# A four-layer graph network: edges handled in pairs of 512-edge chunks, 391 chunks instead of 392, and fewer vector instructions in the blocks between layers 1 and 2

## The chip, the cores and the metric

The kernel runs on one core of a Trainium2 chip. The metric is the time of one execution on the device in microseconds (us), the median of several runs. The engines are named as in the profile: PE (TensorE, matrix products), DVE (VectorE), ACT (ScalarE), POOL (GpSimd) and SP (SyncE, which here only starts DMAs). On-chip memory is SBUF, and PSUM is the small memory that PE writes its results to.

## The reference

12,500 nodes with 48 features each, 200,000 edges that are sorted by their target `dst`, and four residual layers, all in fp32. Each layer normalizes the node features and looks up the rows `h[src]` along the edges; layers 0 and 3 look up `h[dst]` too.

```python
h = relu(layernorm(x))                               # before every layer
# layer 0: two products per edge, summed over the edges of a node
msg = relu(concat([h[dst], h[src], edge_attr_32]) @ W1 + b1) @ W2 + b2
x = x + segment_sum(msg, dst)
# layer 1: softmax of edge_weight1 over the edges of a node
x = x + elu(segment_sum(h[src] * a[:, None], dst))
# layer 2: maximum over the edges of a node
e = (h[dst] - h[src]) @ theta_w.T + theta_b + (h @ phi_w.T + phi_b)[src]
x = x + where(has_edges, segment_max(e, dst), 0)
# layer 3: three products per edge, mean over the edges of a node
m = relu(relu(concat([h[src], h[dst], edge_attr_16]) @ W1 + b1) @ W2 + b2) @ W3 + b3
x = x + h + segment_sum(m, dst) / max(count, 1)
```

## The kernel before

Edges go through the core in chunks of 512 (`CHUNK`), 392 in a layer, with four edges of a chunk on each of 128 partitions (`TJ` is 4). The engines work side by side and every one executes its own list of instructions strictly in order; semaphores tie the lists together. All loops are unrolled, and the order on an engine is written out by the list `stages`: in step c each stage works on the chunk that lies its lag behind, so `(2, scan)` is the scan of chunk c-2.

**Gathers.** Rows of the node table come into the ring `G` of eight chunk slots by indirect DMAs that POOL issues, one for each of the four columns of a chunk (the line `pool.indirect_dma_start(rows[:, slot, j, 0:widths[l]], ...)`, L582). Each takes 128 rows whose numbers POOL reads from an index tile in SBUF. Before chunk n can be fetched, the slot of chunk n-8 must be read out.

**Layers 0 and 3.** PE transposes a chunk into the PSUM tile `pT` (`transpose_rows`, L823); ACT copies the source half to `K` (`copy_src`), and DVE spreads the target rows over a node's edges by a scan along the chunk (`spread_dst`, L1033), in which a mask of zeros and ones says where a new node begins. PE multiplies (`layer_1`, L835; in layer 3 `layer_2`, L842, too), ACT applies relu, DVE sums over the edges by a second scan (`scan`, L1045) whose data are in PSUM:

```python
data = (pH1 if l == 0 else pH2)[c.slot % 2][:, :]
dve.tensor_tensor_scan(S[:, c.slot % 4, :], mask_of(c, slice(0, P)), data, ...)
```

PE turns the sums back into rows (`make_rows`, L854), ACT copies them to `O`, and SP stores them to the DRAM table `prefix`.

**Layers 1 and 2.** These need no product per edge: DVE transposes 32x32 blocks (`turn_in`, `turn_out`) and scans four streams of edges at once (`scan_streams`). In every second chunk one of the four columns isn't gathered but picked by PE: DVE marks (`mark_nodes`) the wanted group of 14 nodes in one-hot matrices, PE multiplies these with the node rows in SBUF in 14 products (`sum_picks`, L800), and DVE selects the row within the group (`pick`).

**Between the layers.** POOL fetches from `prefix` the rows that hold each node's sums (L596), in 14 blocks of 7 x 128 nodes, two blocks in flight in `R`; DVE forms the new `x` block by block, `layernorm` and `finish_norm` make the next `h`, and SP stores it as the next layer's table. Between layers 1 and 2, ACT computes an exponential in each block and PE multiplies the finished `h` blocks (`multiply_h`). Ahead of layers 0 and 3 POOL also scatters rows of `h` to `first_rows` (L545).

Of the kernel before, what the change touches and what calls it, by code (L numbers as in the profile page):

```python
# [45 lines left out]
PICK_GROUPS = 7  # L46
PICK_SLOTS = (1, 3, 5, 7)
PICK_COLUMN = TJ - 1
PICK_AHEAD = 5
PICK_RING = 4  # L50
# [22 lines left out]
def pipeline(eng, stages, turns, loop_turns=None):  # L73

    loop_turns = turns if loop_turns is None else loop_turns
    for k in range(RING):
        for lag, stage in stages:
            if k >= lag:  # L80
                stage(Chunk(0, k - lag))
    if loop_turns > 1:
        with eng.Fori(1, loop_turns) as turn:
            for k in range(RING):
                for lag, stage in stages:
                    stage(Chunk(turn, k - lag))
    for turn in range(max(loop_turns, 1), turns):
        for k in range(RING):
            for lag, stage in stages:
                stage(Chunk(turn, k - lag))  # L90
    for k in range(max(lag for lag, _ in stages)):
        for lag, stage in stages:
            if k < lag:
                stage(Chunk(turns, k - lag))


def build(nc, x_in, src_in, dst_in, dst_prev_in, ea0_in, ea3_in, bound_in, w_in,
# [14 lines left out]
    STREAM = E // QUADS  # L112
    GROUPS = E // GROUP
    TURNS = GROUPS // 2
    NCH = E // CHUNK
    NQ = B // NODE_BLOCKS
    HID = L0_W1.shape[1]
    NP = picks_before(NCH)
    SPAN = B // PICK_GROUPS
    HALF_SPAN = SPAN // 2  # L120
    ZERO_STEP = next(k for k in (7, 6, 5, 3, 2, 1) if EC // 16 % k == 0)
    assert B % NODE_BLOCKS == 0 and GROUPS % 2 == 0 and NCH % RING == 0
    assert B % (2 * PICK_GROUPS) == 0 and NP * SPAN <= 2 * EC
    assert (B + 1) % SEARCH_STEP == 0 and NQ <= 2 * STEPS - 2

# [4 lines left out]
    prefix = [dram(f"prefix{l}", (E, row_width[l]), f32) for l in range(4)]  # L130
# [9 lines left out]
    with ctx:  # L140
# [3 lines left out]
        def sem(name):  # L144
# [8 lines left out]
        empty = sb("empty", [P, B])  # L153
# [57 lines left out]
        pick_x, pick_s = (block_spare[:, i * 2 * NP:(i + 1) * 2 * NP].rearrange("p (a i) -> p a i", a=2) for i in range(2))  # L211
# [9 lines left out]
        onehot = K[:, :, :].rearrange("p a n -> p (a n)")[:, 0:PICK_RING * PICK_GROUPS * P]\  # L221
            .rearrange("p (r g n) -> p r g n", r=PICK_RING, g=PICK_GROUPS)
        chosen_rows = H1[:, :, :].rearrange("p a n -> p (a n)")
        S = sb("S", [P, 4, CHUNK])
        O = sb("O", [P, RING, TJ * WIDE])
        mask_f = sb("mask_f", [P, RING // 2, 2 * CHUNK])
        mask_h = mask_f[:, :, :].bitcast(bf16)
        ex = sb("ex", [P, NCH, TJ])
# [6 lines left out]
        pT = [ctx.enter_context(nc.psum_tensor(f"pT{i}", [P, CHUNK], f32)) for i in range(2)]  # L235
# [6 lines left out]
        pick_sum = [pRows, pOdd]  # L242
        pQ = [pO, [pH1[1], pH2[1]]]
        PAIRED = ((0, 4), (4, NODE_BLOCKS))
        carried = pH1[0][:, 0:(QUADS - 1) * WIDE].rearrange("p (a w) -> p a w", w=WIDE)
# [72 lines left out]
        first_in = per_pair("first_in")  # L318
        mask_in = per_pair("mask_in")
        ea_in = {l: per_pair(f"ea_in{l}_") for l in MLP}  # L320
# [5 lines left out]
        turned_in = per_layer("turned_in", STREAMED)  # L326
        onehot_made = per_layer("onehot_made", STREAMED)
        pick_summed = per_layer("pick_summed", STREAMED)
        pick_chosen = per_layer("pick_chosen", STREAMED)
        picked = per_layer("picked", STREAMED)  # L330
# [10 lines left out]
        rows_stored = per_pair("rows_stored")  # L341
# [3 lines left out]
        def gathers_of(l, slot):  # L345

            return [j for j in range(TJ) if not (l in STREAMED and slot in PICK_SLOTS and j == PICK_COLUMN)]

        def gathered_by(l, c):

            before_l = sum(TURNS * len(gathers_of(k, c.slot)) for k in range(l))
            return 16 * (before_l + (c.turn + 1) * len(gathers_of(l, c.slot)))
# [28 lines left out]
        def _(sp):  # L381
# [25 lines left out]
            for l in range(4):  # L407
# [6 lines left out]
                def load_masks(c, l=l):  # L414

                    if c.slot % CH:
                        return
                    half = c.slot // CH
                    if not (c.fixed and c.n < RING):
                        sp.wait_ge(scanned[l], 2 * (c.n - CH))  # L420
                    mrow = decay_row if l == 1 else restart_row
                    cols = CH * QUAD * TJ
                    for a in range(QUADS):
                        qs = slice(a * QUAD, (a + 1) * QUAD)
                        mdst = mask_f[qs, 2 * half, 0:cols] if l == 1 else mask_h[qs, 2 * half, 0:cols]
                        edges = bass.ds(c.n * (QUAD * TJ) + a * STREAM, cols)
                        sp.dma_start(mdst, mrow[edges].rearrange("(o n) -> o n", o=1).to_broadcast([QUAD, cols]))\
                          .then_inc(stream_mask_in[half], 16)

                def load_pick_rows(n, l=l):  # L430

                    if n >= NCH:
                        return
                    half = n // CH % 2
                    first, stop = picks_before(n), picks_before(n + CH)
                    if n >= 2 * CH:
                        sp.wait_ge(onehot_made[l], picks_before(n - CH))
                    sp.dma_start(mask_f[:, 2 * half, CHUNK:CHUNK + (stop - first) * P],
                                 pick_row[first * P:stop * P].rearrange("(o n) -> o n", o=1)
                                 .to_broadcast([P, (stop - first) * P])).then_inc(pick_row_in[half], 16)  # L440

                def load_streams(c, l=l):

                    if c.slot % CH == 0:
                        load_pick_rows(c.n + CH)
                    load_masks(c)

                def load(c, l=l):

                    if not c.at_pair_start:  # L450
                        return
                    first_turn = c.fixed and c.n < RING
                    done = c.n - (RING - 2)
                    pair = slice(c.slot, c.slot + 2)
                    edges = bass.ds(c.n * CHUNK, 2 * CHUNK)
                    if l in MLP:
                        if not first_turn:
                            sp.wait_ge(transposed[l], done)
                        for i in range(2):
                            sp.dma_start(G[:, c.slot + i, :, 64:112],  # L460
                                         first_view[bass.ds(c.n + i, 1), :, :, :].rearrange("o p j d -> (o p) j d"))\
                              .then_inc(first_in[c.pair], 16)
                        if not first_turn:
                            sp.wait_ge(hidden1[l], done)
# [6 lines left out]
                    if not first_turn:  # L471
                        sp.wait_ge(scanned[l], done)
# [4 lines left out]
                def store(c, l=l, rows_view=rows_view):  # L477

                    if c.at_pair_start:
                        return  # L480
# [5 lines left out]
                if l == 1:  # L486
                    sp.wait_ge(pick_stored, 16)
                    sp.wait_ge(scanned[0], NCH)
# [797 lines left out]
```

## Time and profile before

| what | value |
| --- | --- |
| median of 3 runs | 8394.19 us (8393.05 to 8394.46) |
| time of the profiled execution | 8392.82 us |
| span of its instructions | 8391.0 us, so 1.8 us lie around it |
| POOL busy | 6238.3 us, 74% |
| PE busy | 6596.8 us, 79%, mean granted clock 0.855 |
| DVE busy | 4872.0 us, 58% |
| ACT busy | 2076.8 us, 25% |
| chain that ended last | POOL 20% and "issue" 7% of the span |

Busy shares of the whole span mix four layers with different work. Issuing instructions aren't counted as busy, so an engine that issues without a break can show well under 100%. A row of a timeline gives the start, the length, the engine, the line, the operation, its output and inputs with their shapes, and in brackets the engine's idle time before it and what ended that.

### The profile page before, as it was taken

The page shows a single profiled execution, that of the slowest core. Times are in us where ns is not written, and L with a number is a line of the kernel's source. Part 1 is how long each engine was busy: PE and PEld are TensorE (multiplying, and loading weights), DVE is VectorE, ACT ScalarE, POOL GpSimd, SP SyncE. Part 2 cuts the span into 40 slices and gives each one's busy share as a digit, 9 for nine tenths or more (in the row PEclk, how much of TensorE's full clock was granted, in tenths as well). Part 3 has the DMA queues.
Part 4 walks back from the last instruction along what each step waited for, and adds up shares of the span by engine and source line. Part 5 has one row for each costly group of instructions (what it writes and reads, how often), then busy time and mean ns, then how long its engine had stood idle before and what let it go on. Part 6 is the DMA issues. An engine that isn't in the chain of part 4 may idle for free. (4 is left out here: it accounts for less than half of the span.)

```text
span 8391.0 us, 78917 instructions
## 1 busy us (share of the span) xinstructions
PE 6596.8 (79%) x22904; PEld 4532.3 (54%) x22904; DVE 4872.0 (58%) x7063; ACT 2076.8 (25%) x4698; POOL 6238.3 (74%) x6577
## 2 busy tenths in 40 slices
PE   0388878887749999999669999999508888989883
PEld 0266666665526555555446556555306666666662
DVE  5255555555457767767676666666645555555553
ACT  4133333333212222222220000000004444444441
POOL 6777777777677777777767777777777777777776
PEclk9966666667679999999879999999859888888896
DMA  8344444444423333333223332333214444444442
GB/s 296 76 99 99 98 99 100 100 98 100 83 52 74 74 73 73 73 73 73 60 52 66 66 65 66 66 65 65 53 41 90 91 94 92 93 93 93 93 92 45
DMA packets 1036650, 703.90 MB, mean 84 GB/s; under 512 B 598898, under 2 KB 943844, under 8 KB 1036100
## 3 DMA queue, kind: packets, MB, share of 16 engines
q1 hardware_dynamic: 808400, 481.97, 21.6%
q0 software_dynamic: 211728, 174.66, 15.7%
q10 hardware_dynamic: 16100, 42.23, 1.3%
q8 instruction: 194, 3.18, 0.2%
q14 instruction: 228, 1.87, 0.1%
HBM read 460.42 MB, written 237.79 MB: 83 GB/s over the span
## 5 line engine op out<-in xcount | busy, mean ns | idle before, releaser
L582 POOL DMA_INDIRECT G<-table,idx x3136 | 2967.3, 946 | 964.3 <-issue 954.4
L582 POOL DMA_INDIRECT G<-table,e_dst x2744 | 2589.2, 944 | 871.0 <-issue 829.4
L1033 DVE TENSOR_TENSOR_SCAN K<-mask_f,K,pT 48x512 f32<-48x512 bf16 x784 | 1008.2, 1286 | 1992.8 <-PE pT L823 1840.1
L854 PEld LDWEIGHTS pRows<-w,S 128*128 128x128 f32 x6272 | 1600.7, 327 | 522.3 <-issue 471.9
L823 PE MATMUL pT<-ident,G 128*112 128x128 f32 x3136 | 650.0, 344 | 1208.6 <-DMA G<-table,idx 860.0
L854 PE MATMUL pRows<-w,S 128*128 128x48 f32 x6272 | 1458.7, 388 | 0.4 <-DVE S L1045 0.4
L823 PEld LDWEIGHTS pT<-ident,G 128*112 128x112 f32 x3136 | 439.3, 167 | 1564.1 <-DMA G<-table,idx 1115.3
L800 PE MATMUL pRows<-h,K 128*128 128x343 f32 x2744 | 818.1, 454 | 169.4 <-DVE K L1068 144.4
L1103 DVE STREAM_TRANSPOSE pT<-G 128x256 f32<-128x256 f32 x784 | 359.3, 458 | 968.6 <-DMA G<-table,e_dst 490.2
L800 PE MATMUL pOdd<-h,K 128*128 128x343 f32 x2744 | 815.8, 453 | 43.7 <-DVE H L1083 43.5
L800 PE MATMUL pOdd<-e_all,K 128*128 128x336 f32 x2744 | 797.8, 448 | 64.3 <-DVE H L1083 64.1
L800 PE MATMUL pRows<-e_all,K 128*128 128x336 f32 x2744 | 800.6, 450 | 43.2 <-DVE H L1083 37.1
L800 PEld LDWEIGHTS pRows<-h,K 128*128 128x128 f32 x2744 | 513.9, 190 | 471.0 <-issue 178.0
L720 ACT ACTIVATE G<-G,ex 128x49 f32<-128x49 f32 x1568 | 398.1, 326 | 1320.2 <-DMA G<-table,e_dst 1269.0
L800 PEld LDWEIGHTS pOdd<-e_all,K 128*128 128x128 f32 x2744 | 514.2, 190 | 346.1 <-DVE K L1068 107.1
L693 ACT ACTIVATE K<-pT 48x512 f32<-48x512 f32 x784 | 461.3, 588 | 963.0 <-PE pT L823 941.5
L800 PEld LDWEIGHTS pOdd<-h,K 128*128 128x128 f32 x2744 | 512.8, 189 | 344.2 <-DVE K L1068 79.6
L800 PEld LDWEIGHTS pRows<-e_all,K 128*128 128x128 f32 x2744 | 515.7, 190 | 325.9 <-DVE K L1068 74.6
L1122 DVE TENSOR_TENSOR_SCAN S<-mask_f,S,pT 128x128 f32<-128x128 f32 (+1 forms) x1568 | 634.8, 444 | 0.5
L835 PE MATMUL pOdd<-K,w 128*128 128x512 f32 (+1 forms) x784 | 566.6, 814 | 0.0
L835 PE MATMUL pEven<-K,w 128*128 128x512 f32 (+1 forms) x784 | 558.4, 803 | 1.5 <-ACT K L693 1.5
L608 ACT ACTIVATE ns<-ns,eps 128x7 f32<-128x7 f32 x56 | 16.1, 299 | 2141.1 <-DVE ns L895 2111.9
(166 smaller groups left out, 6051.9 us busy)
## 6 DMA issues: line engine op xcount, KB each, us to landing
mask_f<-same_row SPq DMA_DIRECT2D x392, 256.0 KB
prefix<-O SPq DMA_DIRECT2D x392, 256.0 KB
G<-first_rows SPq DMA_DIRECT2D x784, 96.0 KB, 3.0
prefix<-O SPq DMA_DIRECT2D x392, 192.0 KB
G<-table,idx POOLq DMA_INDIRECT x3136
G<-table,e_dst POOLq DMA_INDIRECT x2744
first_rows<-zeros ACTq DMA_DIRECT2D x14, 2688.0 KB, 10.9
K<-in_ea_dram SPq DMA_DIRECT2D x588, 64.0 KB
```

The source lines that it names most:

```text
L582: pool.indirect_dma_start(rows[:, slot, j, 0:widths[l]], None, table[l], bass.IndirectOffsetOnAxis(ap=at[:, n, j:j + 1], axis=0))\
L608: act.activation(ns[:, q % 2, 2, :], ns[:, q % 2, 1, :], ACT.Sqrt, bias=eps[:, :], scale=1.0 / D)\
L693: act.activation(K[0:D, c.slot, :], pT[c.slot % 2][0:D, :], ACT.Copy).then_inc(src_copied[l], 1)
L720: last = act.activation(g, g, ACT.Copy, scale=ex[:, c.n, j:j + 1])
L800: last = pe.matmul(pick_sum[i % 2][:, k, 0:HALF_SPAN * widths[l]], onehot[:, i % PICK_RING, g, :], node_rows[:, first:first + HALF_SPAN, : ...
L823: last = pe.transpose(o[0:rows_T, :, j], G[:, c.slot, j, 0:rows_T], ident[:, :])
L835: pe.matmul(pH1[c.slot % 2][:, :], w[0:k, :], K[0:k, c.slot, :], start=True, stop=True)\
L854: last = pe.matmul(o, s[:, :, j], (w2_0 if l == 0 else w3_3)[:, :], start=True, stop=True)
L1033: dve.tensor_tensor_scan(K[r, c.slot, :], mask_of(c, r), pT[c.slot % 2][r, :], K[r, (c.slot - 1) % RING, CHUNK - 1:CHUNK], ALU.mult, ALU.add)\
L1103: dve.transpose(by_half(pT[c.slot % 2][:, 0:W4]), by_row(G4[:, c.slot, :, :].rearrange("p j w -> p (j w)")))\
L1122: dve.tensor_tensor_scan(S[:, c.slot % 4, half], mask, pT[c.slot % 2][:, half], S[:, (c.slot - 1) % 4, half.stop - 1:half.stop], op0, op1)\
```

## The change

The unit of work becomes the pair of chunks in all layers ("duo" in the code). There are 391 chunks (200,192 edges) in place of 392 (200,704), so 196 pairs, and the last pair is a single chunk.

- **Layers 0 and 3:** one ACT or DVE instruction handles 1,024 edges instead of 512, PE does both chunks one after the other, and semaphores count pairs. `pT` is one tile of two chunks, no longer two tiles in turns. In layer 3 both PSUM tiles hold one pair, so `relu_2` writes to the SBUF tile `S`, and `scan` reads `S` and writes `S` in place. Layer 3's `make_rows` and `scan` stand one step later and `layer_2` one lag later.
- **Loads and stores** go by four chunks ("half") instead of two.
- **Gathers:** POOL waits for slots once in two chunks. The 392nd chunk has none; layer 2 gathers the four picked columns of its first eight chunks too.
- **Picks:** groups of 10 nodes instead of 14, so 10 products of up to 490 columns instead of 14 of 343, two picks side by side; DVE's part of a pick comes once in four chunks.
- **Between the layers:** `layernorm` is four instructions instead of five. Between layers 1 and 2 two more go, and `finish_norm` of the block before is moved to where DVE waits for the exponential.

```diff
@@ gathers, order of steps
+def in_steps(stages, count):
+    for step in range(count + max(lag for lag, _ in stages)):
+        for lag, stage in stages:
+            if lag <= step < count + lag:
+                stage(step - lag)
...
+            picked = l in STREAMED and n % RING in PICK_SLOTS and n // CH >= FIRST_SET[l]
+            return [j for j in range(TJ) if not (picked and j == PICK_COLUMN)]
...
-                    if n >= RING:
-                        pool.wait_ge((transposed if l in MLP else turned_in)[l], n - (RING - 1))
+                    if n >= RING and n % 2 == 0:
+                        pool.wait_ge((transposed if l in MLP else scanned)[l], (n - RING) // 2 + 1)
@@ ACT, layer 3
-                def relu_2(c, l=l):
-                    act.wait_ge(hidden2[l], c.n + 1)
-                    bank = pH2[c.slot % 2]
-                    act.activation(bank[:, :], bank[:, :], ACT.Relu, bias=b2_3[:, :]).then_inc(relu2[l], 1)
+                def relu_2(d, l=l):
+
+                    act.wait_ge(hidden2[l], d + 1)
+                    if d >= 1:
+                        act.wait_ge(scanned[l], d)
+                    if d >= 2:
+                        act.wait_ge(rows_made[l], d - 1)
+                    w = columns_of(d)
+                    act.activation(S_duo[:, d % 2, 0:w], pH1_duo[1][:, 0:w], ACT.Relu, bias=b2_3[:, :]).then_inc(relu2[l], 1)
@@ PE, order in layers 0 and 3
-                stages = {0: [(0, transpose_rows), (1, layer_1), (3, make_rows)],
-                          3: [(0, transpose_rows), (1, layer_1), (3, make_rows), (1, layer_2)]}[l]
-                pipeline(pe, stages, TURNS, 1)
+                in_steps({0: [(3, make_rows), (0, transpose_rows), (1, layer_1)],
+                          3: [(4, make_rows), (0, transpose_rows), (1, layer_1), (2, layer_2)]}[l], DUOS)
@@ DVE
-                link(dve.tensor_scalar(ns[:, s, 0, :], ns[:, s, 0, :], 1.0 / D, None, ALU.mult))
-                link(dve.tensor_tensor(u[:, s, :, :], x[:, bs, :], over_features(ns[:, s, 0, :]), ALU.subtract))
+                link(dve.scalar_tensor_tensor(u[:, s, :, :], over_features(ns[:, s, 0, :]), -1.0 / D, x[:, bs, :],
+                                              ALU.mult, ALU.add))
...
-                    data = (pH1 if l == 0 else pH2)[c.slot % 2][:, :]
-                    dve.tensor_tensor_scan(S[:, c.slot % 4, :], mask_of(c, slice(0, P)), data,
-                                           S[:, (c.slot - 1) % 4, CHUNK - 1:CHUNK], ALU.mult, ALU.add)\
+                    w = columns_of(d)
+                    data = pH1_duo[d % 2][:, 0:w] if l == 0 else S_duo[:, d % 2, 0:w]
+                    dve.tensor_tensor_scan(S_duo[:, d % 2, 0:w], mask_of_duo(d, slice(0, P)), data,
+                                           S_duo[:, (d - 1) % 2, 2 * CHUNK - 1:2 * CHUNK], ALU.mult, ALU.add)\
                        .then_inc(scanned[l], 1)
...
+                stages = {0: [(2, scan), (0, spread_dst)],
+                          1: [(2, turn_out), (0, place_next), (0, turn_in), (1, scan_streams), (0, choose_next)],
+                          2: [(2, turn_out), (0, place_next), (0, turn_in), (1, scan_streams), (0, choose_next)],
+                          3: [(3, scan), (0, spread_dst)]}[l]
+                in_steps(stages, DUOS)
...
-                        den = ns[:, s, 4, :]
-                        link(dve.tensor_tensor(den, R[:, s, :, D], filled[:, bs], ALU.mult))
-                        link(dve.tensor_tensor(den, den, empty[:, bs], ALU.add))
-                        link(dve.reciprocal(ns[:, s, 5, :], den))
+                        link(dve.reciprocal(ns[:, s, 5, :], R[:, s, :, D]))
...
                         dve.tensor_scalar(u2[:, s, :, :], u[:, s, :, :], 0.0, None, ALU.min).then_inc(elu_arg, 1)
+                        if q:
+                            finish_norm(v, q - 1)
                         dve.wait_ge(elu_exp, q + 1)
```

What stands on DVE at the start of layer 3, before; the first two rows end the last block of `h`, and `mask_f` is the buffer that also holds the masks:

```order
L901 RECIPROCAL ns<-ns 128x7
L902 SCALAR_TENSOR_TENSOR h<-u,ns 128x7x48
L1033 SCALAR_TENSOR_TENSOR K<-mask_f,K,pT0 48x512
L1033 SCALAR_TENSOR_TENSOR K<-mask_f,K,pT1 48x512
L1033 SCALAR_TENSOR_TENSOR K<-mask_f,K,pT0 48x512
L1045 SCALAR_TENSOR_TENSOR S<-mask_f,S,pEven 128x512
L1033 SCALAR_TENSOR_TENSOR K<-mask_f,K,pT1 48x512
L1045 SCALAR_TENSOR_TENSOR S<-mask_f,S,pOdd 128x512
```

And the same place now:

```order
L952 RECIPROCAL ns<-ns 128x7
L953 SCALAR_TENSOR_TENSOR h<-u,ns 128x7x48
L1092 SCALAR_TENSOR_TENSOR K<-mask_f,K,pT 48x1024 x3
L1105 SCALAR_TENSOR_TENSOR S<-mask_f,S 128x1024
L1092 SCALAR_TENSOR_TENSOR K<-mask_f,K,pT 48x1024
```

The second scan has lost its PSUM input (`pEven`, `pOdd`): all its inputs, and its output, are in SBUF now.

What stands on PE at the end of layer 3, from the last chunk's transposes on, before:

```order
L823 MATMUL pT1<-ident,G 112x128 x4
L835 MATMUL pEven<-K,w1_3 128x512
L854 MATMUL pRows<-w3_3,S 128x48 x4
L842 MATMUL pEven<-H1,w2_3 128x512
L835 MATMUL pOdd<-K,w1_3 128x512
L854 MATMUL pRows<-w3_3,S 128x48 x4
L842 MATMUL pOdd<-H1,w2_3 128x512
L854 MATMUL pRows<-w3_3,S 128x48 x8
```

And now, from the same transposes on:

```order
L864 MATMUL pT<-ident,G 112x128 x4
L882 MATMUL pEven<-K,w1_3 128x512 x2
L892 MATMUL pOdd<-H1,w2_3 128x512 x2
L906 MATMUL pRows<-w3_3,S 128x48 x8
L882 MATMUL pEven<-K,w1_3 128x512
L892 MATMUL pOdd<-H1,w2_3 128x512 x2
L906 MATMUL pRows<-w3_3,S 128x48 x8
L892 MATMUL pOdd<-H1,w2_3 128x512
L906 MATMUL pRows<-w3_3,S 128x48 x12
```

Behind the last transposes there were 4 wide products and 16 of the 48-column ones; now there are 8 and 28.

What stands on DVE in the middle of a block between layers 1 and 2, before:

```order
L1201 TENSOR_TENSOR ns<-R,filled 128x7
L1202 TENSOR_TENSOR ns<-ns,empty 128x7
L1203 RECIPROCAL ns<-ns 128x7
L1204 TENSOR_TENSOR ns<-ns,filled 128x7
L1205 TENSOR_TENSOR u<-R,ns 128x336
L1206 TENSOR_SCALAR u<-u 128x336
L1208 SCALAR_TENSOR_TENSOR u<-u 128x336
L1210 SCALAR_TENSOR_TENSOR x<-u,x 128x336
L891 TENSOR_REDUCE ns<-x 128x7
L892 TENSOR_SCALAR ns<-ns 128x7
L893 TENSOR_TENSOR u<-x,ns 128x336
```

And now:

```order
L1281 RECIPROCAL ns<-R 128x7
L1282 TENSOR_TENSOR ns<-ns,filled 128x7
L1283 TENSOR_TENSOR u<-R,ns 128x336
L1284 TENSOR_SCALAR u<-u 128x336
L952 RECIPROCAL ns<-ns 128x7
L953 SCALAR_TENSOR_TENSOR h<-u,ns 128x7x48
L1288 SCALAR_TENSOR_TENSOR u<-u 128x336
L1290 SCALAR_TENSOR_TENSOR x<-u,x 128x336
L942 TENSOR_REDUCE ns<-x 128x7
L943 SCALAR_TENSOR_TENSOR u<-ns,x 128x336
```

Three small instructions are gone, and the two of `finish_norm` (L952, L953) have come in ahead of the instruction that waits for ACT (L1288).

## Rows read from the trace of the kernel before

**Rows 1.** The page, busy time: us, share of the span, instructions.

```profile
PE 6596.8 (79%) x22904; PEld 4532.3 (54%) x22904; DVE 4872.0 (58%) x7063; ACT 2076.8 (25%) x4698; POOL 6238.3 (74%) x6577
```

**Rows 2.** Windows over the gathers of layers 0 to 3: busy us, instructions, granted clock.

```profile
346.40:2263.80 1917.40, 1561.77 (x5439) 1192.67 (x5437) 999.85 (x780) 616.29 (x1168) 1449.45 (x1536) 0.68 0.48 100
2419.80:4132.20 1712.40, 1629.25 (x5488) 1026.67 (x5488) 1194.65 (x2146) 397.08 (x1564) 1294.50 (x1372) 1.00 0.36 73
4302.50:6015.10 1712.60, 1594.71 (x5488) 1029.92 (x5488) 1182.92 (x2148) 0.00 (x0) 1294.68 (x1372) 0.99 0.30 65
6278.40:8235.50 1957.10, 1727.68 (x6227) 1220.19 (x6228) 1000.48 (x780) 874.39 (x1558) 1479.48 (x1568) 0.88 0.44 92
```

**Rows 3.** Groups by line on POOL: count, busy us, mean ns, idle before.

```profile
L582 POOL DMA_INDIRECT G<-table,idx x3136 | 2967.3, 946 | 964.3 <-issue 954.4 <-PE pT L823 9.9
L582 POOL DMA_INDIRECT G<-table,e_dst x2744 | 2589.2, 944 | 871.0 <-issue 829.4 <-DMA table<-e_all 25.6 <-DMA table<-h 9.6
```

**Rows 4.** Waits of POOL: us in total, times, longest.

```profile
POOL G L582 <- issue: 1783.7, 5852, 0.3
...
POOL G L582 <- DMA table<-e_all: 25.6, 1, 25.6
...
POOL R L596 <- DVE x L1210: 15.0, 11, 1.4
...
POOL G L582 <- PE pT L823: 9.9, 5, 8.7
```

**Rows 5.** Timeline of POOL ahead of layer 0, two of its gathers.

```profile
184.41 3.79 POOL L582 DMA_INDIRECT G<-table,idx  x1 [0.30 <-issue]
...
205.98 3.71 POOL L582 DMA_INDIRECT G<-table,idx  x1 [0.30 <-issue]
```

**Rows 6.** Timeline of DVE at the same two times.

```profile
184.02 3.42 DVE L995 TENSOR_TENSOR_SCAN e_all<-e_all,e_w 128x1568 f32<-128x1568 f32 x1
...
205.45 3.48 DVE L1003 TENSOR_TENSOR_SCAN e_all<-e_all,carry,e_w 128x1568 f32<-128x1568 f32 x1 [3.12 <-DMA carry<-carry_dram]
```

**Rows 7.** Timeline in layer 3, a scan and the gather that starts in it.

```profile
7003.64 1.28 DVE L1045 TENSOR_TENSOR_SCAN S<-mask_f,S,pOdd 128x512 f32<-128x512 bf16 x1
7003.69 0.94 POOL L582 DMA_INDIRECT G<-table,idx  x1 [0.30 <-issue]
```

**Rows 8.** Timeline of one block between layers 1 and 2.

```profile
4264.90 0.17 DVE L1202 TENSOR_TENSOR ns<-ns,empty 128x7 f32<-128x7 f32 x1
...
4266.96 0.51 DVE L1208 SCALAR_TENSOR_TENSOR u<-u 128x336 f32<-128x336 f32 x1 [0.55 <-ACT u L740]
...
4267.50 0.51 DVE L1210 SCALAR_TENSOR_TENSOR x<-u,x 128x336 f32<-128x336 f32 x1
...
4268.28 0.94 POOL L596 DMA_INDIRECT R<-prefix,last_row  x1 [1.42 <-DVE x L1210]
4268.58 0.17 DVE L892 TENSOR_SCALAR ns<-ns 128x7 f32<-128x7 f32 x1
...
4270.74 0.20 DVE L901 RECIPROCAL ns<-ns 128x7 f32<-128x7 f32 x1 [0.37 <-ACT ns L608]
...
4276.99 0.51 DVE L1208 SCALAR_TENSOR_TENSOR u<-u 128x336 f32<-128x336 f32 x1 [0.55 <-ACT u L740]
...
4281.44 0.51 DVE L1173 TENSOR_TENSOR pEven<-R,pEven 128x343 f32<-128x343 f32 x1
```

**Rows 9.** Timelines at the start of layer 0 and the ends of layers 0, 1 and 3.

```profile
346.39 0.98 POOL L582 DMA_INDIRECT G<-table,idx  x1 [8.69 <-PE pT L823]
...
2281.59 0.94 POOL L596 DMA_INDIRECT R<-prefix,last_edge  x1 [17.80 <-DMA prefix<-O]
...
4140.76 0.94 POOL L596 DMA_INDIRECT R<-prefix,last_row  x1 [8.51 <-DMA prefix<-O]
...
8247.79 1.09 PE L842 MATMUL pOdd<-H,w 128*128 128x512 f32 x2
...
8248.72 1.84 PE L854 MATMUL pRows<-w,S 128*128 128x48 f32 x8
...
8256.14 0.94 POOL L596 DMA_INDIRECT R<-prefix,last_edge  x1 [20.67 <-DMA prefix<-O]
```

More of the change, by code:

```diff
@@ L412, in _, with load_masks @@
                 rows_view = prefix[l].rearrange("(n p j) d -> n p (j d)", p=P, j=TJ)
-                def load_masks(c, l=l):
-                    if c.slot % CH:
+                def load_masks(half, l=l):
+                    if half >= HALVES:
                         return
[L418 to L421, printed above, removed]
+                    if half >= 2:
+                        sp.wait_ge(scanned[l], CH // 2 * (half - 1))
@@ L494, in _ @@
                 if l in STREAMED:
-                    for pair in range(PAIRS):
-                        sp.wait_ge(rows_stored[pair], 16 * TURNS * (l + 1))
+                    for half in range(2):
+                        sp.wait_ge(half_stored[half], 16 * TURNS * l)
                     for a in range(QUADS - 1):
@@ L501, in _ @@
                 if l == 0:
+                    sp.wait_ge(pick_stored, 16)
+                    sp.wait_ge(scanned[0], DUOS)
+                    for half in range(2):
+                        load_pick_rows(half, 1)
                     sp.wait_ge(ex_stored, 32)
@@ new lines, in copy_rows @@
+                def copy_rows(d, l=l):
+                    act.wait_ge(rows_made[l], d + 1)
+                    half = d // 2
+                    if d % 2 == 0 and half >= 2:
+                        act.wait_ge(rows_stored[half % 2], ((0 if l == 0 else TURNS) + half // 2) * 16)
+                    W = TJ * D
+                    count = len(chunks_of(d))
+                    slots = slice(2 * d % RING, 2 * d % RING + count)
+                    last = act.activation(O[:, slots, 0:W], pO[d % 2][:, 0:count * W].rearrange("p (a w) -> p a w", a=count),
+                                          ACT.Copy)
+                    if d % 2 == 1:
+                        last.then_inc(rows_copied[l], 1)
@@ L845, in make_rows @@
-                def make_rows(c, l=l):
-                    pe.wait_ge(scanned[l], c.n + 1)
-                    if not (c.fixed and c.n < 2):
-                        pe.wait_ge(rows_copied[l], c.n - 1)
-                    w = widths[l]
-                    s = S[:, c.slot % 4, :].rearrange("k (p j) -> k p j", j=TJ)
-                    for j in range(TJ):
-                        o = pO[c.slot % 2][:, j * w:(j + 1) * w]
-                        last = pe.matmul(o, s[:, :, j], (w2_0 if l == 0 else w3_3)[:, :], start=True, stop=True)
+                    bank = pH1_duo[d % 2 if l == 0 else 0]
@@ new lines, in make_rows @@
+                def make_rows(d, l=l):
+                    pe.wait_ge(scanned[l], d + 1)
+                    if d % 2 == 1 and d >= 3:
+                        pe.wait_ge(rows_copied[l], (d - 1) // 2)
+                    w = widths[l]
+                    for i in range(len(chunks_of(d))):
+                        s = S[:, d % 2 * 2 + i, :].rearrange("k (p j) -> k p j", j=TJ)
+                        for j in range(TJ):
+                            o = pO[d % 2][:, (i * TJ + j) * w:(i * TJ + j + 1) * w]
+                            last = pe.matmul(o, s[:, :, j], (w2_0 if l == 0 else w3_3)[:, :], start=True, stop=True)
```

632 lines of the change are left out of this document (331 added, 301 removed).

## The prediction, made before the changed kernel ran

> **What bounds the kernel now.** I read the windows over the four gather stretches first, because the busy shares of the whole span mix stages: POOL shows 74% there [rows 1], which hides that it never rests. In each stretch the windows give a length and the number of POOL's gathers [rows 2]. One divided by the other is 1917.4/1536 = 1.248 us in layer 0, 1712.4/1372 = 1.248 in layer 1, 1712.6/1372 = 1.248 in layer 2 and 1957.1/1568 = 1.248 in layer 3: the same number four times, under four different loads. Then the groups by line: a gather is 0.944 to 0.946 us busy and the idle time before it is put down to issue [rows 3]; the other 0.30 is that. The waits of POOL confirm it. Beside 1783.7 us of issue in 5,852 pieces, gathers wait 25.6 us once for a load and 9.9 us, in five pieces, for transposes, 8.7 of it at the start of layer 0 [rows 4, 9]. So inside the layers POOL never waits for a slot. The four stretches are 7299.5 us of the 8391.0; the other 1091.5 are the search ahead of layer 0, the ends of the layers and the blocks between them.
>
> The nearest follower is PE in layer 1, busy 1629 of 1712 us at a granted clock of 1.00, the 2.4 GHz level [rows 2]. DVE is 50% to 70% busy in the stretches. So handling two chunks by one DVE or ACT instruction saves work that nobody waits for. What counts is the number of gathers, what stands outside the stretches, and anything that makes one gather longer.
>
> **Fewer gathers.** One chunk fewer is four gathers fewer in layers 0 and 3, and three in layers 1 and 2, whose 392nd chunk has one column picked; layer 2 gets four back for its first eight chunks. That is -4 -3 +1 -4 = -10, at 1.248 us **-12.5**.
>
> **The start of layer 0.** The first transposes are now those of a pair, behind four loads of first rows and a mask of 2,048 columns, where there were two loads and 1,024. POOL waits 8.69 there for transposes [rows 9]; I take **+4**, between 1.5 (a few loads more in the queue) and 8 (that wait doubled). Ahead of it `layernorm` has one instruction fewer, in some 14 blocks of which few are waited for: 14 x 0.17 [rows 8] is the most, 2.4; I take **-1.5**, between 0 and that.
>
> **The ends of the layers.** Ahead of the first fetch POOL waits 17.80, 8.51 and 20.67 us for the store of the last rows [rows 9]. In layer 3 the listing of PE's instructions shows 28 of the 48-column products behind the last transposes, where there were 16, and 8 wide ones for 4. Eight of the first take 1.84 us, two wide ones 1.09 [rows 9]. Twelve more are 12/8 x 1.84 = 2.8 us at that rate, but each of the three groups waits for a scan and is followed by a copy; twice that, 5.5, and four wide ones at about 1 us each: **+9.5**, between 5 (the products alone) and 12. Layer 0 has no second wide product: one group more, a product and a larger store, **+4** (2 to 6). In layers 1 and 2 a store of up to four chunks in place of two: **+2** each (0 to 4). Together +17.5, between 7 and 26.
>
> **The block between layers 1 and 2.** From one block's L1208 to the next are 4276.99 - 4266.96 = 10.03 us [rows 8], and POOL, with seven fetches at 1.248 = 8.74, waits for DVE 11 times, 15.0 in all [rows 4]. DVE loses three instructions at 0.17 to 0.20 us, the wait of 0.55 for ACT's exponential, since `finish_norm` now lies in it, and 0.37 behind ACT's root: 0.57 + 0.55 + 0.37 = 1.5, so its period is 8.5 and POOL's 8.74 takes over. All 11 waits less the usual 0.30 are 15.0 - 3.3 = 11.7. I take **-8.5**, since fetches will now meet other DVE instructions (the next part); bounds -11.7 and -5. What is queued behind the moved pair is L1208 and L1210, which the next fetch waits for: if ACT were done earlier than the pair, they would come up to 0.7 later, still under POOL's period. The 25.6 of the first gather in layer 2 waits for a load behind the last blocks; DVE comes there some 3 us earlier: **-3** (0 to -5).
>
> Up to here: -12.5 + 4 - 1.5 + 17.5 - 8.5 - 3 = **-4.0 us**. That alone could not be told from no change.
>
> **The scan of layer 3.** The listing of DVE's instructions shows one more thing, and it decides. The second scan of layer 3 read its data from PSUM; now its data are in `S`, so mask and data are both in SBUF. The trace has only two large scans of that kind, ahead of layer 0 [rows 6]. The scan L995 runs from 184.02 to 187.44. A gather starts in it at 184.41 and is 3.79 long instead of 0.94: it ends at 188.20, 0.76 behind the scan's end [rows 5]. At L1003, 205.45 to 208.93, a gather starts at 205.98 and is 3.71 long, to 209.69, again 0.76 behind. So a gather that starts inside such a scan is held until it is over: by 2.85 and 2.77 us, which is the remaining time of the scan, 3.03 and 2.95, less 0.184. Scans with a PSUM input don't do this: a gather starting 0.05 into one of 1.28 takes 0.94 [rows 7], and the means of 944 and 946 over 5,880 gathers [rows 3] leave no room for it in layers 0 and 3, where DVE is busy half of the time with little but such scans [rows 2].
>
> The Trainium skill (*SBUF — State Buffer*, section "Who interferes with whom") states that a VectorE instruction with two SBUF inputs contends with a GpSimd instruction that reads SBUF and not with one that only writes it; and in *Perfetto Trace Analysis*, section "DMA Instruction — SWDGE (GPSIMD)", that GpSimd's DMA instructions read no tensor. The two together would make layer 3's scan harmless and the time about 8389; the two held gathers above disagree, by 2.8 us each.
>
> Length of the new scan, 128x1024: in proportion to the SBUF scans 3.45 x 1024/1568 = 2.25; twice the PSUM one's 1.28 is 2.56, a little less for one fixed part; I take 2.33. Gathers start every 1.248 us and the scan follows landings and PE, so on average the next gather starts 0.62 into it: held by 2.33 - 0.624 - 0.184 = 1.52 us, once a pair. A second one isn't, as the next scan is a pair (10 us) later. Of 196 scans some 193 lie in the stretch: 193 x 1.52 = **+293**. Lower bound, with a scan of 2.25 and a rhythm that makes the next gather start late in it: 2.25 - 1.25 - 0.18 = 0.82, 158 in all. Upper bound, with 2.56 and gathers that start at its beginning: 2.38, 459 in all. Nothing hides it: POOL has no slack in layer 3 and its gathers are the chain.
>
> **The sum.** The profiled execution took 8392.8 us, 1.4 under the median of 8394.2. 8392.8 - 4.0 + 293 = **8682 us**.
>
> **Rivals.**
> - *No hold* (the time goes by the terms of -4.0): 8389. For it: the two held gathers ran in another stage, beside scans of fp32 masks, and were two of thousands; the new mask is bf16. Against it: the same gather instruction, the same kind of scan, both fully held. Its condition is that a gather starting in the new scan runs 0.94. The two sections of the Trainium skill named above come to this case.
> - *Faster*: no hold, and the ends of the layers cost nothing because what is added lies under the stores' latency: -4.0 - 17.5 = -21.5, 8371. It decides once the ends cost less than 4.7 of the 17.5. Against it: PE's rows come after the last gather, and nothing else runs there.
> - *A slot wait on top of the hold.* Slots come free by pairs, and in layer 1 PE has little room: 1629 us over 98 sets of picks is 16.6 of the 17.5 us that POOL takes for four chunks [rows 2]. The picks multiply 10 x 490 columns in place of 14 x 343, 2% more. Were PE 10% longer, at 18.3 a set, POOL would wait 0.8 x 98 in each of two layers, 160 us, and the time be about 8840.
>
> **Chances.** Hold without a slot wait 0.88, no hold 0.07, no hold and free ends 0.02, slot wait as well 0.03. A change of 0.2%, 17 us, is about what a measurement of this kernel can tell from none. So faster is 0.03, the same 0.07, slower 0.90. The range: the hold's bounds of 158 and 459 are reached only by a rhythm locked to one phase. A scan's start follows the landing of gathers and two stages of PE and ACT, none of which is tied to POOL's pitch, so I expect the phases to spread and take 1.52 with 0.55 on either side, 106 us, and 6 on the small terms: 8570 to 8795. The rest, both the cases without a hold and a locked rhythm, holds less than 2 in 10.
>
> **What would show it.** In the profile of the changed kernel: layers 0 to 2 still 1.248 us a gather, and layer 3 some 293 us over its 1564 x 1.248 = 1952, with no more waiting of POOL for PE; about 193 gathers of layer 3 longer than 1 us, each ending 0.76 behind the end of a scan, and their group's mean at 944 + 293/1.564 = 1130 ns. Scans near 2.33 us. Between layers 1 and 2 fetches without the 11 waits for DVE; the waits ahead of the first fetches 4, 2 and 9.5 us longer. The forecast is wrong if layer 3's gathers stay at 944 ns, if POOL starts to wait for slots, or if gathers start at one phase of the scan.

## The result, and the profile after

The changed kernel takes 8670.76 us, the median of 8 runs (8662.29 to 8677.38), against 8393.62 us before (8391.19 to 8396.32): 1.033 times as long, 95% interval 1.0319 to 1.0341. The forecast was 8682. The profiled execution took 8686.24 us, 15 more than the median, with a span of 8684.1. In it every gather took a little longer than in the profile before, in every layer; over all of POOL's transfers that is some 11 us, which may be most of those 15; how long gathers took in the other runs isn't known. So the stretches are compared by the gather.

The windows over the gathers of layers 0 to 3 answer to [rows 2]; columns: the stretch, its length, busy us (instructions) of PE, PEld (its weight loads), DVE, ACT and POOL, granted clock, DMA share, GB/s.

```profile
346.30:2261.07 1914.77, 1566.08 (x5400) 1234.54 (x5401) 910.81 (x388) 502.48 (x580) 1447.79 (x1532) 0.73 0.46 99
2418.00:4128.89 1710.89, 1588.84 (x3844) 736.34 (x3842) 1083.56 (x1748) 374.96 (x1560) 1293.67 (x1369) 0.97 0.35 72
4285.54:6001.60 1716.06, 1549.44 (x3840) 727.73 (x3840) 1074.90 (x1744) 0.00 (x0) 1297.59 (x1373) 0.98 0.30 64
6266.30:8518.70 2252.40, 1792.12 (x6163) 1321.65 (x6164) 910.32 (x387) 722.11 (x772) 1775.69 (x1564) 0.79 0.36 80
```

In layers 0, 1 and 2 the pitch from one gather to the next is 1914.77/1532 = 1710.89/1369 = 1716.06/1373 = 1.250 us, 0.0016 over [rows 2]. DVE's busy time fell by 9% in every layer and ACT's by 18% in layer 0 and 17% in layer 3, and in these stretches it bought nothing. Layer 3 is 2252.4 us long where 1564 x 1.250 is 1955: 297 us too many. POOL's busy time there rose from 1479.48 us in [rows 2] to 1775.69, by 296, although four gathers are gone. So nothing new is waited for: the gathers themselves are longer. The group of POOL's gathers in layer 3's stretch alone (count, busy us, mean ns, idle before) says the same, 1135 ns against the 946 of [rows 3], with all the idle time still put down to issue:

```profile
L594 POOL DMA_INDIRECT G<-table,idx x1564 | 1775.7, 1135 | 476.7 <-issue 476.7
```

The timeline of POOL and DVE in layer 3, which answers to [rows 7] (start, length, engine, line):

```profile
7004.17 2.35 DVE L1105 TENSOR_TENSOR_SCAN S<-mask_f,S 128x1024 f32<-128x1024 bf16 x1 [4.24 <-ACT S L733]
7004.33 2.95 POOL L594 DMA_INDIRECT G<-table,idx  x1 [0.30 <-issue]
7007.58 0.94 POOL L594 DMA_INDIRECT G<-table,idx  x1 [0.30 <-issue]
...
7012.03 2.35 DVE L1105 TENSOR_TENSOR_SCAN S<-mask_f,S 128x1024 f32<-128x1024 bf16 x1 [2.18 <-ACT S L733]
7012.58 2.56 POOL L594 DMA_INDIRECT G<-table,idx  x1 [0.30 <-issue]
```

The first scan ends at 7006.52, the gather that started in it at 7007.28, 0.76 later; the second scan ends at 7014.38 and its gather at 7015.14, again 0.76 later. The next gather is 0.94 long. Every one of the 192 scans that ran while gathers were still issued held one of them, none two; the gathers ended 0.75 to 0.76 us behind the scan, and were 1.55 us too long on average. A scan is 2.35 long.

The waits of POOL, which answer to [rows 4] (total, times, longest):

```profile
POOL R L613 <- DMA prefix<-O: 71.4, 4, 30.5
...
POOL G L594 <- DMA table<-e_all: 21.0, 1, 21.0
...
POOL G L594 <- PE pT L864: 11.6, 1, 11.6
```

The wait of fetches for DVE, 15.0 in [rows 4], is gone; those for the stores of `prefix` have grown. The first fetches behind layers 0, 1, 2 and 3, and the first gather of layer 0, answer to [rows 9]:

```profile
346.30 0.99 POOL L594 DMA_INDIRECT G<-table,idx  x1 [11.61 <-PE pT L864]
...
2281.48 0.94 POOL L613 DMA_INDIRECT R<-prefix,last_edge  x1 [20.71 <-DMA prefix<-O]
...
4138.66 0.94 POOL L613 DMA_INDIRECT R<-prefix,last_row  x1 [10.07 <-DMA prefix<-O]
...
6011.30 0.95 POOL L613 DMA_INDIRECT R<-prefix,last_row  x1 [10.04 <-DMA prefix<-O]
...
8548.90 0.94 POOL L613 DMA_INDIRECT R<-prefix,last_edge  x1 [30.54 <-DMA prefix<-O]
```

And a block between layers 1 and 2, which answers to [rows 8]: DVE's period is 4226.15 - 4216.94 = 9.21 us in place of 10.03, and L1288 no longer waits for ACT.

```profile
4215.49 0.51 DVE L1283 TENSOR_TENSOR u<-R,ns 128x336 f32<-128x336 f32 x1
4215.54 1.28 POOL L613 DMA_INDIRECT R<-prefix,last_row  x1 [0.31 <-issue]
...
4216.28 0.19 DVE L952 RECIPROCAL ns<-ns 128x7 f32<-128x7 f32 x1
...
4216.94 0.50 DVE L1288 SCALAR_TENSOR_TENSOR u<-u 128x336 f32<-128x336 f32 x1
4217.12 1.13 POOL L613 DMA_INDIRECT R<-prefix,last_row  x1 [0.30 <-issue]
...
4220.95 0.52 DVE L1254 TENSOR_TENSOR pEven<-R,pEven 128x343 f32<-128x343 f32 x1 [0.78 <-DMA R<-prefix,last_row]
...
4226.15 0.50 DVE L1288 SCALAR_TENSOR_TENSOR u<-u 128x336 f32<-128x336 f32 x1
```

Fetches are issued without a gap there, and two of the seven meet a DVE instruction with two SBUF inputs, L1283 and L1288: 1.28 and 1.13 instead of 0.94. L1283 reads `R` and `ns` and writes `u`, so it isn't writing in place, as layer 3's scan now does, that holds a transfer. Seven times 1.25 and these 0.53 are 9.28: the period is POOL's, and DVE waits 0.78 for the landing of a block.

### The profile page after: what moved, and what is told of

It reads as the page before. It is cut to its first block, busy times and chain, and to the rows that moved or that the text cites. A ratio compares the mean times of both kernels' runs of the same rounds, so it can differ in the third digit from the quotient of the medians.

```text
span 8684.1 us, 61291 instructions
## 1 busy us (share of the span) xinstructions
PE 6651.8 (77%) x19658; PEld 4120.6 (47%) x19658; DVE 4476.3 (52%) x5400; ACT 1793.5 (21%) x3322; POOL 6533.9 (75%) x6567
## 4 chain that ended last, share of the span: by engine, by line
POOL 41%; PE 33%; issue 21%; DVE 2%; DMA 1%; ACT 1%; SPq 0%; ACTq 0%; POOLq 0%; DVEq 0%
POOL G L594 35%; PE pRows L906 14%; PE pEven L882 7%; PE pT L864 6%; POOL R L613 4%; PE pOdd L882 3%; PE pOdd L892 3%; POOL first_rows L557 2%; DVE S L1186 1%; DMA block_dst<-in_dst_dram,block_idx 1%; ACT G L748 1%; DMA first_rows<-zeros 0%; DVE pT L1171 0%; POOL block_dst L566 0%; DVE G L1148 0%
## 5 line engine op out<-in xcount | busy, mean ns | idle before, releaser
L1092 DVE TENSOR_TENSOR_SCAN K<-mask_f,K,pT 48x1024 f32<-48x1024 bf16 x392 | 920.1, 2347 | 1583.6 <-PE pT L864 1583.6
L822 PE MATMUL pRows<-h,K 128*128 128x490 f32 (+1 forms) x1960 | 816.9, 575 | 95.6 <-DVE h L953 87.0
L882 PE MATMUL pEven<-K,w 112*128 112x512 f32 (+1 forms) x1174 | 853.2, 869 | 0.0
L822 PE MATMUL pRows<-e_all,K 128*128 128x480 f32 (+1 forms) x1920 | 773.7, 563 | 68.9 <-DVE K L1122 68.9
L1105 DVE TENSOR_TENSOR_SCAN S<-mask_f,S 128x1024 f32<-128x1024 bf16 x196 | 459.9, 2346 | 608.2 <-ACT S L733 608.2
L822 PE MATMUL pOdd<-h,K 128*128 128x490 f32 x980 | 498.2, 590 | 77.7 <-DVE G L1122 77.7
L1186 DVE TENSOR_TENSOR_SCAN S<-mask_f,S,pT 128x256 f32<-128x256 f32 (+1 forms) x784 | 526.3, 711 | 0.0
L822 PE MATMUL pOdd<-e_all,K 128*128 128x480 f32 x960 | 466.0, 567 | 57.2 <-DVE G L1122 57.2
L822 PE MATMUL pOdd<-h,G 128*128 128x490 f32 x980 | 489.3, 581 | 0.0
L822 PE MATMUL pOdd<-e_all,G 128*128 128x480 f32 x960 | 461.5, 563 | 0.0
```

The lines of the kernel that those rows point to most:

```text
L822: last = pe.matmul(pick_sum[i % 4][:, 0:(stop - first) * widths[l]], onehot[i % 4][:, g, :], (h if l == 1 else hq)[:, first:stop, :].rearr ...
L882: last = pe.matmul(bank[:, i * CHUNK:(i + 1) * CHUNK], w[0:k, :], K[0:k, (2 * d + i) % RING, :], start=True, stop=True)
L1092: dve.tensor_tensor_scan(K_duo[r, d % PAIRS, 0:w], mask_of_duo(d, r), pT_all[r, 0:w], K_duo[r, (d - 1) % PAIRS, 2 * CHUNK - 1:2 * CHUNK], ...
L1105: dve.tensor_tensor_scan(S_duo[:, d % 2, 0:w], mask_of_duo(d, slice(0, P)), data, S_duo[:, (d - 1) % 2, 2 * CHUNK - 1:2 * CHUNK], ALU.mult ...
L1186: last = dve.tensor_tensor_scan(S_duo[:, d % 2, at], mask, pT[d % 2][:, at], S_duo[:, (d - 1) % 2, at.stop - 1:at.stop], op0, op1)
```

## Experiments

**The scan's data back in PSUM.** Two theories. A: a gather that starts in a scan with both inputs in SBUF is held until that scan ends. R: working by pairs slows layer 3, whatever memory the scan reads. This kernel keeps the pairs and moves only the data. `relu_2` then no longer waits for scan and rows, the scan waits for `make_rows` as in layer 0, and `layer_2` waits for the scan of the pair before instead of its relu.

```diff
...
-                    act.activation(S_duo[:, d % 2, 0:w], pH1_duo[1][:, 0:w], ACT.Relu, bias=b2_3[:, :]).then_inc(relu2[l], 1)
+                    bank = pH1_duo[1][:, 0:columns_of(d)]
+                    act.activation(bank, bank, ACT.Relu, bias=b2_3[:, :]).then_inc(relu2[l], 1)
...
-                        pe.wait_ge(relu2[l], d)
+                        pe.wait_ge(scanned[l], d)
...
-                    data = pH1_duo[d % 2][:, 0:w] if l == 0 else S_duo[:, d % 2, 0:w]
+                    data = pH1_duo[d % 2 if l == 0 else 1][:, 0:w]
```

> Theory A (gathers are held while layer 3's scan reads both inputs from SBUF): the pairs stay, only relu_2 writes in place in PSUM again and the scan reads PSUM, so layer 3's gathers are back at 944 ns and 1.248 us each, and the time is that of the changed kernel less its 299 us of held time: about 8385, within 10 of the kernel before. Rival R (pairs as such slow layer 3, whatever memory the scan reads): stays at about 8670. If layer_2, which now waits for the scan of the pair before, can't keep up with POOL, slot waits of POOL would show and the time lie between.

Measured: 8383.62 us against 8394.09, ratio 0.9987 (0.9978 to 0.9996). Theory A gave 8385. The scan is as long as before the edit; in the timeline of this kernel's layer 3 the gathers that start 0.13 and 1.38 into it aren't touched, and none of the 1,564 took over 1 us:

```profile
7006.88 2.35 DVE L1101 TENSOR_TENSOR_SCAN S<-mask_f,S,pOdd 128x1024 f32<-128x1024 bf16 x1 [2.21 <-ACT pOdd L729]
7007.01 0.94 POOL L594 DMA_INDIRECT G<-table,idx  x1 [0.30 <-issue]
7008.26 0.94 POOL L594 DMA_INDIRECT G<-table,idx  x1 [0.30 <-issue]
```

The window over layer 3's 1,564 gathers in this kernel has PE busier than in the changed one, and POOL at 1953.30/1564 = 1.249 us again, so no slot wait came with the edit:

```profile
6260.50:8213.80 1953.30, 1805.08 (x6164) 1331.15 (x6165) 909.26 (x387) 716.94 (x772) 1475.70 (x1564) 0.84 0.40 92
```

R falls: all of the loss hangs on the memory of the scan's data. Between the two medians lie 8670.76 - 8383.62 = 287 us. By the Trainium skill (*SBUF — State Buffer*, section "Who interferes with whom") a VectorE instruction with two SBUF inputs contends with a GpSimd instruction that reads SBUF; the trace agrees, by 1.55 us a gather, if a gather, whose row numbers lie in an SBUF tile, counts as one that reads. The Trainium skill (*Perfetto Trace Analysis*, section "DMA Instruction — SWDGE (GPSIMD)") has it that GpSimd's DMA instructions read no tensor, and these held gathers don't fit that. Which access of a gather is held, no run here tells.

**The same thing alone in the kernel before.** Chunks, order and all else stay; relu_2 writes to `S`, and the 512-column scan reads it there.

```diff
-                    bank = pH2[c.slot % 2]
-                    act.activation(bank[:, :], bank[:, :], ACT.Relu, bias=b2_3[:, :]).then_inc(relu2[l], 1)
+                    if c.n >= 3:
+                        act.wait_ge(scanned[l], c.n - 2)
+                    if c.n >= 4:
+                        act.wait_ge(rows_made[l], c.n - 3)
+                    act.activation(S[:, c.slot % 4, :], pH2[c.slot % 2][:, :], ACT.Relu, bias=b2_3[:, :]).then_inc(relu2[l], 1)
...
-                    data = (pH1 if l == 0 else pH2)[c.slot % 2][:, :]
+                    data = pH1[c.slot % 2][:, :] if l == 0 else S[:, c.slot % 4, :]
```

> The kernel before with one thing changed: layer 3's relu_2 writes to S and the 512-column scan reads it there. Theory A with a hold until the end of the scan less 0.18: a gather that starts s into a scan of 1.28 us is held by 1.28 - s - 0.18 for s under 1.10, on average over a pitch of 1.248 1.10*1.10/(2*1.248) = 0.48 us, times 388 scans: 187 us more, 8580 (8540 to 8620). A' (a fixed price for each held gather, as in the changed kernel, 1.5 us): 388 * 0.88 * 1.5 = 510 more, 8900. R (pairs are the cause): 8394, no change.

Measured: 8547.66 us against 8394.09, ratio 1.0183 (1.0170 to 1.0197): 154 us more, where the law "held to the scan's end" gave 187, within its 8540 to 8620, a fixed price for each held gather 510, and pairs as the cause none. Its timeline in layer 3:

```profile
7009.04 1.28 DVE L1048 TENSOR_TENSOR_SCAN S<-mask_f,S 128x512 f32<-128x512 bf16 x1
7009.35 1.73 POOL L582 DMA_INDIRECT G<-table,idx  x1 [0.30 <-issue]
...
7012.88 1.28 DVE L1048 TENSOR_TENSOR_SCAN S<-mask_f,S 128x512 f32<-128x512 bf16 x1
7013.88 1.04 POOL L582 DMA_INDIRECT G<-table,idx  x1 [0.30 <-issue]
...
7020.17 1.30 DVE L1048 TENSOR_TENSOR_SCAN S<-mask_f,S 128x512 f32<-128x512 bf16 x1
7020.22 0.94 POOL L582 DMA_INDIRECT G<-table,idx  x1 [0.30 <-issue]
```

The first gather ends 0.76 behind its scan, the second too (7014.92 against 7014.16), so what a gather pays is what is left of the scan. The third starts 0.05 behind the scan's start and isn't held; the scan is 0.02 longer instead. Of the 389 scans that ran while gathers were still issued 279 held one, by 0.59 on average, 165 us in the profiled execution, which took 8559.82. The Trainium skill (*SBUF — State Buffer*, section "Summary: rules for kernel authors") says of a DVE instruction with two SBUF inputs beside a GpSimd one that reads SBUF that the second one to issue fully blocks until the first finishes. The held gathers agree with it, up to the scan's end. The other way round these traces don't: of layer 3's scans in the changed kernel 141 started while a gather was running, with up to 0.92 us of it left, and took 2.35 us like the others.

**The scan in two pieces.** If a hold ends with the instruction that holds, two scans of 512 in place of one of 1,024 should let POOL through between them. In layer 3 of the changed kernel:

```diff
-                    dve.tensor_tensor_scan(S_duo[:, d % 2, 0:w], mask_of_duo(d, slice(0, P)), data,
-                                           S_duo[:, (d - 1) % 2, 2 * CHUNK - 1:2 * CHUNK], ALU.mult, ALU.add)\
-                       .then_inc(scanned[l], 1)
...
+                    for i in range(w // CHUNK):
+                        cs = slice(i * CHUNK, (i + 1) * CHUNK)
+                        carry_in = S_duo[:, (d - 1) % 2, 2 * CHUNK - 1:2 * CHUNK] if i == 0 else S_duo[:, d % 2, CHUNK - 1:CHUNK]
+                        part = dve.tensor_tensor_scan(S_duo[:, d % 2, cs], mask_of_duo(d, slice(0, P))[:, cs], data[:, cs],
+                                                      carry_in, ALU.mult, ALU.add)
+                        if i < w // CHUNK - 1:
+                            link(part)
+                    part.then_inc(scanned[l], 1)
```

> The changed kernel with layer 3's scan of 1,024 columns from SBUF cut into two of 512, one right behind the other. If POOL gets in between the two (a hold ends with the instruction that holds): the first holds a gather by 0.48 us on average, as in the run on the kernel before; the gather then ends 0.75 behind the first scan and the next one starts some 1.0 behind it, when the second scan of 1.28 has 0.3 or less to go, 0.1 more. 193 * 0.55 = 106 us over the 8384 of the scan from PSUM, 8490 (8460 to 8520). If POOL doesn't get in before the second scan has run too: 8670 or a little more.

Measured: 8474.26 us against 8393.41, ratio 1.0096 (1.0080 to 1.0111), 91 us over the scan from PSUM. POOL does get in:

```profile
7019.29 2.60 DVE L1113 TENSOR_TENSOR_SCAN S<-mask_f,S 128x512 f32<-128x512 bf16 x2 [3.92 <-ACT S L733]
7019.53 1.80 POOL L594 DMA_INDIRECT G<-table,idx  x1 [0.30 <-issue]
7021.63 1.01 POOL L594 DMA_INDIRECT G<-table,idx  x1 [0.30 <-issue]
7022.94 0.94 POOL L594 DMA_INDIRECT G<-table,idx  x1 [0.30 <-issue]
```

The row joins both scans, 7019.29 to 7021.89. The first gather is 0.86 too long, though 2.36 of the pair of scans were left when it started, and ends at 7021.33 while the second still runs. The next starts at 7021.63, still in the second scan, and is 0.07 too long. Two thirds of the loss, 197 of 287 us, go without leaving SBUF.

**finish_norm back at its place** between layers 1 and 2, with the scan from PSUM:

```diff
-                    if v < 4 and q and (v != 2 or q == NQ):
+                    if v < 4 and q:
...
-                        if q:
-                            finish_norm(v, q - 1)
                         dve.wait_ge(elu_exp, q + 1)
```

> As e1, with finish_norm between layers 1 and 2 back behind the exponential's instructions, at the head of the next block. If the move is what hides ACT's 0.55 and 0.37 us, DVE's period is about 10.03 - 0.57 = 9.5 us against POOL's 8.74 and POOL waits again, 0.7 in each of 12 blocks: some 8 us over e1. If the three small instructions alone made the block POOL's: within 2 us of e1.

Measured: 8389.15 us against 8394.09, ratio 0.9994 (0.9985 to 1.0003), 5.5 over the first experiment. Among POOL's waits that for DVE is back:

```profile
POOL R L613 <- DVE x L1284: 9.8, 10, 1.0
```

In the timeline of a block L1282 (L1288 of the changed kernel) waits for ACT again, and the fetch for L1284:

```profile
4226.59 0.51 DVE L1282 SCALAR_TENSOR_TENSOR u<-u 128x336 f32<-128x336 f32 x1 [0.55 <-ACT u L769]
4227.13 0.51 DVE L1284 SCALAR_TENSOR_TENSOR x<-u,x 128x336 f32<-128x336 f32 x1
4227.91 0.94 POOL L613 DMA_INDIRECT R<-prefix,last_row  x1 [1.01 <-DVE x L1284]
```

From the first fetch to layer 2's first gather it is 4288.16 - 4135.51 = 152.65 us, in the first experiment 4282.22 - 4135.16 = 147.06, and before 161.74. So the move brings 5.6, and the rest of the change at this place, which takes three instructions out of the block, the other 9.1.

**Earlier lags in layer 3**, with the scan from PSUM; PE's list, and ACT's and DVE's to match:

```diff
-                          3: [(4, make_rows), (0, transpose_rows), (1, layer_1), (2, layer_2)]}[l], DUOS)
+                          3: [(0, transpose_rows), (1, layer_1), (3, make_rows), (1, layer_2)]}[l], DUOS)
```

> As e1, with layer 3's stages at the lags they had before the change (make_rows 3 behind PE's and layer_2 after it in the same step as layer_1, scan 2 behind), in pairs. After the last transposes two chunks' rows and two wide products fewer are left, some 3.7 + 1.9 us and a step of waiting between them: the wait ahead of the last layer's first fetch falls from 30.5 to about 22, and the time is some 8 us under e1, about 8377. If the longer queue at the end isn't what made that wait: as e1.

Measured: 8381.88 us against 8394.09, ratio 0.9984 (0.9975 to 0.9993), 1.7 under the first experiment where 8 were expected, and the wait at the end is still 29.64. The miss is in the premise that PE is free when the last transposes come. PE's rows at the end of layer 3 in this kernel:

```profile
8213.60 3.71 PE L902 MATMUL pRows<-w,S 128*128 128x48 f32 x16
...
8217.14 3.47 PE L888 MATMUL pOdd<-H,w 128*128 128x512 f32 x4
...
8220.40 0.82 PE L860 MATMUL pT<-ident,G 128*112 128x128 f32 x4
8221.06 1.88 PE L878 MATMUL pEven<-K,w 112*128 112x512 f32 x4
```

From the last gathers on PE is busy nearly without a gap, and the last transposes stand behind 7 us of older products. They start at 8220.40, 7.7 us behind the end of the last gather; in the first experiment's kernel, at 8217.47, it was 4.9. The products behind them end 17.8 us later here and 21.5 there. So of the 3.7 us that the shorter lags took from behind the last transposes, 2.8 came back ahead of them.

**Another order of layer 3's step**, with the scan from PSUM; ACT's and DVE's lists match it, DVE's scan lags by one pair:

```diff
-                          3: [(4, make_rows), (0, transpose_rows), (1, layer_1), (2, layer_2)]}[l], DUOS)
+                          3: [(1, layer_1), (0, transpose_rows), (1, layer_2), (2, make_rows)]}[l], DUOS)
```

> As e1 (scan from PSUM), with layer 3's step on PE as layer_1 of the pair before, transposes, layer_2 of the pair before, rows of the pair but one before. In the run with the earlier lags PE was the bound of the end: 19 us of products were left behind the last transposes, and those came 5 us late. Here about 14 are left and nothing stands ahead of the last transposes but one wide pair: the wait ahead of the last fetches falls from 30.4 to about 21, the time to 8374. Against it: the rows of a pair now need the scan of the step before; if that is late, PE falls behind POOL, slot waits of POOL appear and the time is above 8384.

Measured: 8376.5 us against 8393.41, ratio 0.9981 (0.9972 to 0.9990). The gain is 7 us over the first experiment. The wait at the end fell from 30.36 to 26.11, not to 21; in the next experiment's kernel, with the same layer 3, it is 27.99, so of the 7 us the profiles show only 2 to 4 at this place. PE carries more of layer 3 inside the stretch now (1881.12 us busy against 1805.08), still without a slot wait, and in the last 8 us of products it has a granted clock of 0.50, the 1.2 GHz level, by the windows of this kernel:

```profile
6262.30:8215.70 1953.40, 1881.12 (x6189) 1272.23 (x6189) 911.55 (x388) 706.95 (x775) 1475.77 (x1564) 0.84 0.42 92
...
8214.00:8222.00 8.00, 7.23 (x28) 5.47 (x27) 5.27 (x3) 3.53 (x5) 0.44 (x1) 1.00 0.03 4
8222.00:8230.00 8.00, 7.22 (x23) 4.96 (x22) 2.47 (x2) 2.27 (x3) 0.00 (x0) 0.80 0.14 49
8230.00:8238.00 8.00, 7.24 (x26) 6.04 (x26) 1.28 (x1) 1.48 (x3) 0.00 (x0) 0.50 0.00 0
```

**The same in layer 0**, on top of that one: `[(1, layer_1), (0, transpose_rows), (2, make_rows)]`, with ACT's and DVE's lists to match.

> As e6, with layer 0 in the same manner (rows lag two pairs, not three, and stand last in the step). One pair's rows, 3.7 us, fewer are left at layer 0's end: its wait of 19.5 falls to about 15.5, and the time is 4 us under e6, about 8370. If PE isn't the bound at layer 0's end: as e6.

Measured: 8375.85 us against 8393.41, ratio 0.9979 (0.9970 to 0.9988). That can't be told from the kernel of the last experiment, where 4 us less were expected. The wait at layer 0's end is 20.50 where 15.5 was expected; it was 20.80 in the first experiment's kernel and 23.42 in the last one's, which have the same layer 0, so it shows no clear gain there. These two are the fastest kernels here, some 17 us (0.2%) under the kernel before and 295 under the changed one.

## Why the prediction came out as it did

**What bounds the kernel.** Held. POOL's pitch in layers 0 to 2 didn't gain from 9% less work on DVE, and the step that decided was the one that makes a gather longer.

**The hold in layer 3.** Held, in mechanism and size: 293 us were forecast, the medians give 287 and the profile 297. Of its parts, 2.33 us for the scan was 2.35; the gathers that met it started 0.61 us into it on average against 0.62; each was held by 1.55 against 1.52; the 0.76 behind the scan's end, read off two gathers ahead of layer 0, was 0.75 to 0.76 in all 192 cases. One of the forecast's grounds carried less than it seemed to: the gather of [rows 7] that a PSUM scan didn't hold starts 0.05 into that scan, and so early a gather gets through beside an SBUF scan too, as the one at 7020.22 did; it was the means of [rows 3] that spoke for PSUM. What didn't hold is the picture of phases that spread evenly: 87 of the 192 started between 0.50 and 0.63 us into the scan. That the mean came out right with half of the starts in one place is partly luck, and a kernel whose rhythm settles elsewhere would have gone nearer to one of the bounds.

**The small terms** were -4 in sum; without the hold the medians give 8383.62 - 8394.09 = -10. By rows 9 and their answers above, the waits at the ends grew by 2.9, 1.6 and 9.9 us behind layers 0, 1 and 3 where 4, 2 and 9.5 were forecast; behind layer 2 it was 7.48 for the fetch at 6022.54 of the kernel before and is 10.04, 2.6 more for a forecast of 2. That makes 16.9 where 17.5 was forecast. The first wait of layer 0 grew by 2.9 (4 forecast), but POOL came to it just as much earlier, and the first gather starts at 346.30 as before at 346.39: the terms +4 and -1.5 came to 0.

**The block between layers 1 and 2** was the mis-sized term: -8.5 and -3 were forecast for it and the wait behind it. From the first fetch to layer 2's first gather it is now 4285.54 - 4138.66 = 146.9 us, before 4302.50 - 4140.76 = 161.7 [rows 2, 9]: -14.9. All of the 11 waits went, 11.7 without their usual 0.30, and the wait for the load fell by 4.6 and not 3. That is 16.3; fetches that meet DVE's instructions took back 1.4, where 3.2 had been allowed for, since the kernel before had such fetches too: its 98 fetches here were 2.4 us too long in all, and now they are 3.8. The period came out as POOL's, as forecast, but at 9.2 us instead of 8.74, for the same held fetches.

**The rivals.** No hold, and a gain, are refuted by the rows above. A slot wait came in none of the kernels, though PE is busy 96% of layer 3 in the second last one.

Not settled: why the scan settles where it does against POOL's pitch, and what an even shorter piece of scan would give; neither was tried.

## What to carry to other kernels

When POOL issues indirect transfers without a break, look at the memories of every long DVE instruction's inputs: one that reads two tensors from SBUF stops a transfer that starts in it until it ends, and one that reads PSUM for one of them doesn't. The price is the remaining time of that instruction, so a long instruction costs more than two halves. It doesn't show as a wait: POOL's busy time grows, and with it the mean of its transfers (1135 ns for 946 here). Making work cheaper on engines that nobody waits for buys nothing, so a move that frees PSUM or joins instructions has to be priced by what it does to the engine that never rests.

## What the runs showed of the hardware that was not expected

A scan of 1,024 columns takes 2.35 us whether its data lie in PSUM or in SBUF, so the move cost DVE itself nothing: the whole price was POOL's. Between two scans back to back, with some 0.03 us between them (2.60 for two of 1.28), POOL got its turn. The first 0.09 us of such a scan decide: in layer 3 of the changed kernel 15 gathers started within 0.09 us behind the start of a scan and took 0.94 us, with a scan at most 0.06 us longer, and all 192 that started 0.10 us into one or later were held. That is no rule for other instructions, as the fetch at 4215.54, held though it starts 0.05 into L1283, shows. And two SBUF inputs are not the only case: in the kernel before, a transfer of `first_rows` that started in L1011, a TENSOR_SCALAR of 0.98 us with its one tensor input in SBUF, took 1.69 us where the median of its kind is 0.97.
